# Delta steps one head at a time, z copies ahead of rounding, delta output turned inside a down chunk

**Trace summary.** One profiled execution on the slowest core, in us unless ns is written; L12 is line 12 of the kernel. 1 busy time (PEld: TensorE's weight loads), 2 busy tenths in 40 slices (PEclk: granted clock), 3 DMA queues, 4 the chain that ended last, 5 costly groups with the idle time before them and its releaser, 6 DMA issues.

```text
span 4239.3 us, 64738 instructions; the slowest of 8 cores (4211.2 to 4239.3 us)
## 1 busy us (share of the span) xinstructions
PE 3639.1 (86%) x22007; PEld 1856.4 (44%) x22007; DVE 1863.2 (44%) x3805; ACT 1757.7 (41%) x3135; POOL 259.9 (6%) x480
## 2 busy tenths in 40 slices
PE   1007699999999999999999999899999999999689
PEld 0003444544445444554445544554445544554334
DVE  5531514662166515662165405662165405651344
ACT  2554525551364315551365315551364316551122
POOL 0000000000000000000000000000000000000000
PEclk9998799999999999999999999999999999999899
DMA  7779355845421163214331153114421153114211
GB/s 230 234 232 155 63 130 119 150 110 169 145 100 51 55 213 113 68 46 152 142 105 51 51 218 112 63 46 159 149 95 51 60 208 113 63 46 164 79 60 70
DMA packets 91459, 492.01 MB, mean 116 GB/s; under 512 B 11144, under 2 KB 11305, under 8 KB 62728
## 3 DMA queue, kind: packets, MB, share of 16 engines
q0 software_dynamic: 66176, 363.70, 29.1%
q1 hardware_dynamic: 22664, 90.61, 6.1%
q10 hardware_dynamic: 2304, 33.56, 2.6%
HBM read 501.79 MB, written 59.51 MB: 132 GB/s over the span
## 4 chain that ended last, share of the span: by engine, by line
PE 62%; DVE 11%; DMA 6%; ACT 6%; issue 5%; DVEq 5%; ACTq 3%; SPq 0%; POOL 0%; POOLq 0%
PE psD L1160 21%; PE psD L1377 11%; PE psD L657 5%; PE psD L1544 4%; PE psD L1291 3%; DVE z L1425 3%; PE psX L1565 3%; PE psY L1565 3%; PE psD L676 2%; PE psY L236 2%; PE psX L236 2%; DVE otok L1271 1%; PE psD L763 1%; PE psX L1136 1%; ACT qo L363 1%
## 5 line engine op out<-in xcount | busy, mean ns | idle before, releaser
L1377 PE MATMUL psD<-ringq,yqf 128*128 128x512 fp8e4 x4096 | 945.4, 380 | 31.3 <-ACT tslc L1403 15.6
L1377 PEld LDWEIGHTS psD<-ringq,yqf 128*128 128x128 bf16 x4096 | 390.3, 98 | 461.1 <-issue 61.2
L1160 PE MATMUL psD<-ff,ring 128*128 128x512 bf16 x2048 | 464.1, 380 | 0.0
L1172 ACT ACTIVATE hid<-psD,b1b 128x512 bf16<-128x512 f32 x128 | 87.9, 687 | 746.8 <-PE psD L1160 746.6
L657 PE MATMUL psD<-h,ring 128*128 128x512 bf16 x1536 | 369.1, 387 | 10.6 <-DMA ring<-w_v 6.8
L1160 PEld LDWEIGHTS psD<-ff,ring 128*128 128x128 bf16 x2048 | 201.1, 98 | 243.2 <-issue 3.2
L1403 ACT ACTIVATE tslc<-psD,ystat 128x512 bf16<-128x512 f32 x256 | 175.6, 686 | 253.5 <-PE psD L1377 223.2
L1425 DVE SCALAR_TENSOR_TENSOR z<-psD,ystat,tslc 128x512 bf16<-128x512 f32 x256 | 191.7, 749 | 153.8 <-PE psD L1377 113.0
L676 PE MATMUL psD<-qcb,ring 128*128 128x512 bf16 x768 | 208.9, 398 | 58.4 <-ACT ff L701 49.1
L1160 PE MATMUL psD<-h,ring 128*128 128x512 bf16 x1024 | 246.8, 384 | 9.2 <-DMA ring<-s_wf 8.0
L1160 PE MATMUL psD<-do_feat,ring 128*128 128x512 bf16 x1024 | 241.9, 379 | 0.0
(11 more groups left out here) (308 smaller groups left out, 5520.2 us busy)
## 6 DMA issues: line engine op xcount, KB each, us to landing
ring<-s_wf POOLq DMA_DIRECT2D x120, 1024.0 KB, 6.1
x<-x SPq DMA_DIRECT2D x16, 2048.0 KB, 11.8
ringq<-s_wg POOLq DMA_DIRECT2D x64, 512.0 KB, 3.6
ringq<-s_wu POOLq DMA_DIRECT2D x64, 512.0 KB, 3.6
ringq<-s_wd POOLq DMA_DIRECT2D x64, 512.0 KB, 4.2
ring<-s_cv POOLq DMA_DIRECT2D x48, 512.0 KB, 4.2
wsl<-w_g SPq DMA_DIRECT2D x8, 2048.0 KB, 32.0
wsl<-w_u ACTq DMA_DIRECT2D x8, 2048.0 KB, 18.4
```

The lines of the kernel that those rows point to most:

```text
L1160: i = e.matmul(ps[b][:, :], chunk(sl, k), part(k), start=(k == 0), stop=(k == 31))
L1377: i = e.matmul(ps[b][:, :], yqf[it % 2][:, k * 512 + t2 * 128:k * 512 + t2 * 128 + 128], sl[:, k * 512:(k + 1) * 512], start=(k == 0), sto ...
```

**Timings so far.**

| what | value |
|---|---|
| time, median of 3 runs | 4235.02 us |
| the profiled execution's own time | 4240.92 us |
| its span, slowest core | 4239.3 us |
| TensorE busy | 3639.1 us (86%) |
| VectorE busy | 1863.2 us (44%) |
| ScalarE busy | 1757.7 us (41%) |
| TensorE's share of the chain that ended last | 62% |

**Reference program.**

```python
# attention, per head (4 heads of 256), in chunks of 32 rows of the sequence
att = where(tri, 0, -(kb @ k.T)); for i in range(1, chunk): att[i, :i] += att[i] @ att   # a triangular inverse
att = att + eye;  u = att @ v;  w = att @ kb
# scan over chunks
u_adj = u_i - w_i @ S
o_i   = q_i @ S + where(strict, 0, q_i @ k_i.T) @ u_adj
S     = S + k_i.T @ u_adj
# gate from [h, fir_short(v), fir_long(v), delta_out] @ W_fuse1 -> gelu -> W_fuse2 -> four weights per head
o = p0 * fir_s + p1 * fir_l + p2 * delta_out + p3 * v;  y = x + rmsnorm(o) @ W_o
# FFN, 1024 -> 4096 -> 1024; act_quant rounds a row to 127 steps of its largest absolute value
z = silu(act_quant(ln(y)) @ Wg) * (act_quant(ln(y)) @ Wu)
out = y + act_quant(z) @ Wd
```

**Modification.** Four things. A delta step is now one head's: 88 places in the gate/up phase, half as far apart, the heads taking turns. In a head's first step the semaphore that says that P0 is there is raised before the add that makes A. At the end of the gate/up phase `dve_zmax` of block 2 goes behind the first takes of z and two more roundings on VectorE, and ScalarE takes j = 0 ahead of the first rounding of block 1 and j = 2 behind it. The four turns of the delta output (`pe_do`) move from behind the fourth down chunk into it, two at matmul 16 and two at matmul 24, and VectorE copies them ahead of the fourth chunk's result. The loops of the first tile call two steps in a row, as before.

```diff
     def delta_steps(t):
-        return [(t, rd, st) for rd in range(2) for st in range(NSTEP)]
-
-    def pe_step(e, w, t, rd, st):
-        for sl in range(2):
-            pe_delta(e, w, t, rd * 2 + sl, sl, st)
+        return [(t, rd, st, sl) for rd in range(2) for st in range(NSTEP) for sl in range(2)]
+
+    def pe_step(e, w, t, rd, st, sl):
+        pe_delta(e, w, t, rd * 2 + sl, sl, st)
...
             e.tensor_tensor(T["P0"][:, :], T["Tn"][:, :], rep(cst["mbd"], NC), ALU.mult)
-            e.drain()
-            e.tensor_tensor(T["A"][:, :], T["P0"][:, :], rep(cst["ident"], NC), ALU.add).then_inc(*s["dv"].mark(*key))
+            e.drain().then_inc(*s["dv"].mark(*key))
+            e.tensor_tensor(T["A"][:, :], T["P0"][:, :], rep(cst["ident"], NC), ALU.add)
...
-    def dve_step(e, w, t, rd, st):
-        for sl in range(2):
-            dve_delta(e, w, t, rd * 2 + sl, sl, st)
-        if (rd, st) == (1, NSTEP - 1):
+    def dve_step(e, w, t, rd, st, sl):
+        dve_delta(e, w, t, rd * 2 + sl, sl, st)
+        if (rd, st, sl) == (1, NSTEP - 1, 1):
...
         dve_zz(e, w, it, 7, 3)
-        dve_zmax(e, w, it, 7, 2)
         dve_z_take(e, w, it, 0)
         dve_zrnd(e, w, it, 1, 2, 4)
+        dve_zmax(e, w, it, 7, 2)
         dve_z_scale(e, w, it, 2)
...
         act_gate_up(e, w, it, 7, 3)
-        act_zq(e, w, it, 1, 0, 2)
-        act_z_take(e, w, it, 0)
-        act_zq(e, w, it, 1, 2, 4)
+        act_z_take_one(e, w, it, 0, 0)
+        act_zq(e, w, it, 1, 0, 1)
+        act_z_take_one(e, w, it, 0, 2)
+        act_zq(e, w, it, 1, 1, 4)
         act_zq(e, w, it, 2, 0, 4)
...
+    def act_z_take_one(e, w, it, t2, j):
+        act_take(e, w, zfeat(it, t2)[:, j * 1024:(j + 1) * 1024], XY[j], 1, "z", it, t2, j)
...
                 if k % 8 == 0:
                     emptied(w, XY[k // 8], "z", it, t2, k // 8)
+                if front and t2 == NC - 1 and k in (16, 24):
+                    pe_do(e, w, it + 1, k // 8 * 2 - 4)
+                    pe_do(e, w, it + 1, k // 8 * 2 - 3)
...
-        if front:
-            for c in range(NC):
-                pe_do(e, w, it + 1, c)
         ring_used[ring_pos[it, "d", 3]] = ("full" + b, s["full" + b].n[0])
...
     def dve_down_rest(e, w, it):
         front = it + 1 < NT
-        dve_down(e, w, it, 0, NC - 1)
         if front:
             for c in range(NC):
                 dve_do(e, w, it + 1, c)
+        dve_down(e, w, it, 0, NC - 1)
+        if front:
             for k in sorted(DOWN_AT):
                 dve_fl(e, w, it + 1, DOWN_AT[k])
```

More of the change, by code:

```diff
@@ L1115, in act_delta, with act_step @@
             e.drain().then_inc(*s["da"].mark(*key))
[L1117 to L1120, removed]
+    def act_step(e, w, t, rd, st, sl):
+        act_delta(e, w, t, rd * 2 + sl, sl, st)
+        if (rd, st, sl) == (1, NSTEP - 1, 1):
             e.drain().then_inc(*s["da"].mark(t, "end"))
@@ L1524, in act_z_take @@
         for j in (0, 2):
-            act_take(e, w, zfeat(it, t2)[:, j * 1024:(j + 1) * 1024], XY[j], 1, "z", it, t2, j)
+            act_z_take_one(e, w, it, t2, j)
+    def act_z_take_one(e, w, it, t2, j):
+        act_take(e, w, zfeat(it, t2)[:, j * 1024:(j + 1) * 1024], XY[j], 1, "z", it, t2, j)
     DOWN = (("D0", "D1", "D2", "D3"), ("X0", "Y0", "X1", "Y1"))
@@ L1633, in run_pe @@
                     pe_v_turn(e, w, t, g)
-                for n, st in enumerate(steps):
+                for n in range(len(steps) // 2):
                     if n < 8:
@@ L1638, in run_pe @@
                         pe_fl(e, w, t, FIRST_AT[n])
-                    pe_step(e, w, *st)
+                    pe_step(e, w, *steps[2 * n])
+                    pe_step(e, w, *steps[2 * n + 1])
                 for c in range(NC):
@@ L1736, in run_dve @@
                         dve_fl(e, w, t, FIRST_AT[n])
-                    dve_step(e, w, *st)
+                    dve_step(e, w, *steps[2 * n])
+                    dve_step(e, w, *steps[2 * n + 1])
                 for c in range(NC):
@@ L1784, in run_act @@
                         act_fl(e, w, t, FIRST_AT[n])
-                    act_step(e, w, *st)
+                    act_step(e, w, *steps[2 * n])
+                    act_step(e, w, *steps[2 * n + 1])
                 continue
```

**Outcome.** About level: a run takes 0.46% less time than it did.

The kernel after takes 4218.81 us (median; 4208.93 for the fastest run). Against the kernel before on the same chip the ratio is 0.9954, 95% interval 0.9937 to 0.9971: about 19 us faster, with an interval of 12 to 27 us. The forecast was 45 us faster. The median over all six runs includes two in which cores of a die ran at a lower clock; the ratios, and all that follows, leave such runs and dies out. The time lies inside the forecast range of 4165 to 4222 us, near its upper end, but the gain is less than half of the one forecast.

A forecast was written before the change was run, and what follows sets the result against it. TensorE was taken to bound the kernel, with only its idle time, about 11 us per gate/up phase, to be won. 4235 - 40 - 2 - 12 + 4 = 4185 us, stated as 4190 for likely new waits; range 4165 to 4222.

The forecast's parts named there:

- The delta steps: Gate/up phases: heads apart no longer queue behind each other's VectorE and ScalarE work; 40 us off TensorE's waits.
- the largest: TensorE's 19.8 us wait at L921 for VectorE's P0 and A, in the delta steps: 16 us taken off.
- the wait for the state's copy: TensorE's 8.4 us wait at L976 in the delta steps: 6 us taken off.
- the smaller waits of the steps: TensorE's remaining, smaller waits at the delta steps: 6 us taken off.
- the forecast's mechanism: Delta steps: each head keeps its distance between steps but no longer queues behind the other's VectorE and ScalarE work.
- The FFN's banks: FFN matmuls at L1377 wait 28 us for banks ScalarE and VectorE empty late: 12 us taken off.
- The early mark: P0's mark comes before the add, not after it: 2 us off in the first tile, where it acts alone.
- The delta output: Second down half waits 12.0 us in seven waits for do_feat; copies end under fourth-chunk matmuls: minus 12 us.
- The order of the z copies: First down chunk starts 1.4 us earlier, lost one chunk later: plus 0.5 us in each of eight tiles, plus 4.

**Why the prediction was wrong.**

The prediction said 45 us faster and the kernel became about 19 us faster. The direction was right; one term of the sum, the delta steps under the FFN, was nearly three times too large.

**The delta steps: forecast 40 us in the gate/up phases, measured 14.** The forecast took TensorE's waits at the delta steps for the effect of one head queueing behind the other on VectorE and ScalarE. It took 16 of 20 us off the largest, TensorE's wait before the transposes of a head's second step (step 1; the steps count from 0), 6 of 8.4 off the wait for the state's copy, 6 for the smaller waits of the steps, and 12 of 28 off the FFN's waits for its banks. The step that failed is the first: with the whole change these transposes, with those of A, still wait 19.8 us. The main cause of the small gain is that this wait is set by how much work VectorE has in steps 0 and 1, and spreading the steps leaves that work as it is. VectorE's timeline in the kernel after, core 1, around the wait of the second head in the second round:

```profile
1316.55 0.74 DVE L1422 SCALAR_TENSOR_TENSOR z<-psD,ystat,tslc 128x512 bf16<-128x512 f32 x1
1317.42 0.69 DVE L1428 TENSOR_REDUCE zmax<-z 128x1 f32<-128x512 bf16 x1
1318.03 1.12 DVE L1011 SCALAR_TENSOR_TENSOR Yt<-psX,br,k_mstrict 128x128 bf16<-128x128 f32 x4
1319.24 0.43 DVE L1015 TENSOR_TENSOR P<-Yt,k_mbd 128x512 bf16<-128x512 bf16 x1
1319.79 0.43 DVE L1017 TENSOR_TENSOR A<-P,k_ident 128x512 bf16<-128x512 bf16 x1
1320.13 0.68 DVE L1019 TENSOR_TENSOR loc<-psY,k_mloc 128x512 bf16<-128x512 f32 x1
1320.73 0.68 DVE L1022 TENSOR_TENSOR c<-psY,k_mC 128x512 bf16<-128x512 f32 x1
1321.33 0.68 DVE L1023 TENSOR_TENSOR c<-psY,k_mC 128x512 bf16<-128x512 f32 x1
1322.28 0.75 DVE L1422 SCALAR_TENSOR_TENSOR z<-psD,ystat,tslc 128x512 bf16<-128x512 f32 x1 [0.28 <-issue]
```

There is hardly a gap in it: every line starts within 0.3 us of the end of the last. A head's steps 0 and 1 are 1.12 + 0.43 + 0.43 + 3 x 0.68 = 4.0 us of VectorE, two heads 8.0, with the FFN's own 1.4 us for each block of z between them. TensorE reaches a head's next step after ten FFN matmuls at 216 ns (2.2 us) and the other head's small matmuls. In this round the work does not fit between the places. In the first of a phase's two rounds (each round does two of the four heads), where VectorE has no block of z between these steps, it nearly does, and there the forecast's mechanism worked: with the steps apart and nothing else changed, the wait at step 1 fell from 1.33 to 0.36 us in the first round, but only from 1.89 to 1.75 us in the second (means over tiles and cores), and the wait before the transposes of A rose from 0.2 to 0.55 us. The Trainium skill, in VectorE: DVE Perf Modes, section on the TRN2 errata, gives an fp32 tensor_tensor add as (N + 151) / 0.96 ns, 691 ns at 512 elements. Its figure is for sources in SBUF; the rows here that read PSUM, at 0.68 us, are 1 to 2% under it.

Three runs show it. The clearest is the kernel before, heads together and nothing spread, with 0.68 us of VectorE work per head taken out of step 0 (the local product of q and k copied by ScalarE, without its mask): the wait at step 1 fell from 21.0 to 14.1 us and a gate/up phase from 155.0 to 152.9 us, as much as the whole change brought there. With the same edit in the kernel after, the waits at the transposes fell from 20.9 to 8.7 us and each phase from 153.0 to 150.8 us. And the steps apart alone, without any other part of the change, brought 155.0 to 152.6 us and a time ratio of 0.9964 (0.9950 to 0.9979).

Of the smaller terms, the wait for the state's copy did not shrink at all (8.4 us before, 8.9 after); the other waits of the steps fell from 11.8 (5.3 + 3.9 + 2.6) to 6.8 us (3.5 + 1.8 + 1.5), near the 6 us forecast. What the phases gained beyond the waits of over 0.15 us came in good part from shorter gaps on TensorE, 0.95 us per phase before and 0.24 after, which the forecast did not count.

**The FFN's banks: forecast 12 us off 28, measured 2.** This is part of the 40 and the 14 above. TensorE's waits for VectorE to empty an FFN bank went from 13.5 to 6.5 us. But the waits for ScalarE rose from 14.8 to 19.9 us, and from 15 waits to 27: the copies of single steps stand ahead of its evictions at more places. This shift is seen also with the steps apart alone (21.1 us, 29 waits, counted from 700 us on, where the kernel before has 15.6 us in 16). That the copies are what makes ScalarE late was read from the order of its work and is not shown: no run took them away.

**The early mark: forecast 2 us in the first tile and part of the 16, measured nothing.** Behind the transpose that waits for P0 stands one that waits for the bank emptied by the local product, which VectorE does after the add all the same. With the mark put back a wait of 1.65 us stood where two of 1.20 and 0.63 had been, the gate/up phase took 152.6 us, 0.4 less, and the first tile's steps took 119.2 us against 119.0.

**The delta output: forecast 12 us, measured 12 to 14.** Alone it gave 0.9968 (0.9958 to 0.9979), 13.6 us, and 1.7 us for each of seven tiles by stages. Right.

**The order of the z copies: forecast 4 us lost, measured 7 lost alone (2 to 11 by its interval, 5 by stages), about 2 by stages inside the whole change.** The forecast had the first down chunk start earlier and the gain lost again at the second, and so it came: alone, the first chunk starts 1.6 us earlier and the first half of the down projection grew from 34.8 to 37.0 us. The forecast looked for all of the loss at VectorE's copy, though, and most came as a new wait of 1.6 us for ScalarE's. That copy stands on ScalarE behind the four roundings of block 2, so it did not come earlier when the first chunk did; the late maximum, which puts off the first of these roundings by 0.5 us, moved the start of the second chunk by 0.35 us.

By stages the parts sum to 24 us (14 + 12 - 2), inside the 12 to 27 us of the timed interval. That the time itself, 4218.81 us, fell inside the forecast range of 4165 to 4222 us is owed to the width of the range and not to the term for the delta steps.

**What to carry to other kernels.**

Before steps are spread out to remove a wait, add up the work of the engine that is waited for between the two points, the work of other stages on that engine included: where its timeline is dense, spreading keeps the wait, and moving one operation to an idler engine shortens it. Raising a semaphore earlier helps only if the very next instruction does not wait for later work of the same engine. When a queue's order is changed to serve the first of several chunks, read what the second waits for: if that does not come earlier too, the gain is lost there.

**What the runs showed of the hardware.**

**A short fall of TensorE's clock inside a busy phase.** In the kernel after the granted clock falls to 1.2 GHz in the middle of 33 of the 56 gate/up phases with delta steps (seven on each of eight cores), about 81 us into the phase and for some 3 to 7 us. In the kernel before it does so in 5 of 56. Windows of core 1 (us, busy us of PE, PEld, DVE, ACT, POOL with their counts, PEclk, DMA share, GB/s), kernel after:

```profile
1306.00:1320.00 14.00, 12.35 (x93) 6.99 (x92) 7.95 (x20) 6.47 (x12) 0.53 (x1) 1.00 0.11 39
1320.00:1326.00 6.00, 4.71 (x29) 2.49 (x30) 5.31 (x9) 1.20 (x2) 0.00 (x0) 0.72 0.01 3
1326.00:1332.00 6.00, 5.77 (x61) 3.77 (x59) 4.77 (x8) 3.49 (x7) 0.53 (x1) 1.00 0.25 87
```

With P0's mark put back behind the add, the same place:

```profile
1318.00:1324.00 6.00, 3.95 (x35) 2.39 (x36) 5.24 (x10) 1.28 (x3) 0.00 (x0) 1.00 0.00 0
```

The waits ahead of the fall were 1.20 and 0.63 us, where the other kernel had one of 1.65, and four small matmuls that took 0.39 us together take 0.63. The Trainium skill, in TensorE: Matmul & The Clock Gate, section What's actually happening, says that the clock follows how busy the array has recently been; the rows agree so far as the fall comes behind idle time. With the mark put back the clock fell in 6 of 56 phases, each of them the first with delta steps on its core. In the kernel after, the 14 phases with the longest falls took 154.0 us and the other 42 took 152.7, so that nearly all of the 0.4 us between the two kernels lies in those 14. That the two waits in a row bring the fall is not shown: in the 23 phases of the kernel after in which the clock stayed up they added up to 1.8 us or more as well. What decides between such phases is open.

**The cores do not reach the same stage together.** In the kernel before, the first gate/up phase with delta steps begins at 753.5 us on core 1 and at 775.4 us on core 2; in the kernel after, at 752.2 us on core 4 and 775.5 us on core 6. Most cores fall into an early or a late group, and which core is in which changes from run to run. The slowest core is one of the late ones, so that a change of 20 us is better read stage by stage, over all cores, than from the spans of two slowest cores.
